# Where the row matmuls of the second layer norm stand, and where the squares that they read are kept

## Chip, cores and metric

The kernel runs on all 8 cores of one Trainium2 chip, one sequence of the batch on each core, with the same weights on all. The time is in device microseconds of the slowest core. Most executions agree within 0.3%. Before the change: median 324.97 us of 3 runs (324.45 to 325.07).

## What is computed

Input x is (8, 2048, 1024) in f32. A gated linear recurrence on a layer-normed input is added to it, then a soft mixture of 8 experts on the layer norm of that.

```
x = x + attn(layernorm(x));  x = x + ffn(layernorm(x))

attn(x): h = x / max(norm(x), 1e-12) * sqrt(1024) * gamma
         q, kv, a = split(h @ w_qkva.T);  a = sigmoid(a)
         y_t = a_t * y_(t-1) + kv_t        # over the tokens
         return q * y
ffn(x):  gate = softmax(x @ Wg + bg)       # 8 experts
         h = relu(x @ W1[e] + b1[e])       # 1024 -> 128
         return sum_e gate_e * (h @ W2[e] + b2[e])
```

## The kernel before

**Tiling.** The 2048 tokens are worked in four chunks of 512 (NCH = 4, TC = 512). Activations lie with the channels on the 128 partitions, as 8 tiles (KC = 8) of 128 channels by 512 tokens.

**Phases.** `phase_a(c)` (L637), called A(c) here, runs 8 groups, one for each tile j of channels: three projections of 8 matmuls each (L653; a, kv, q), a sigmoid on ScalarE after the first (L660), the scan over the tokens on VectorE after the second (L666), the product with q after the third (L675), then the residual sum into `xb`, on GpSimd for chunks 1 to 3 (L689). The five PSUM banks of the ring are taken in turn. `phase_f(c)` (L719), called F(c), runs the 8 experts' first layers (L743, 8 matmuls each, eviction L746), then 8 output tiles (L762, eviction L765). Ahead of every four of them `open_quad` (L727) puts four matmuls of 32 rows (L733), which need four banks of the ring to be free. The order is A(0), A(1), F(0), A(2), F(1), A(3), F(2), F(3).

**Hooks.** Every engine works off its own queue in the order in which the program was written. The side work is put between the groups by a dictionary of hooks: key (j, 0), (j, 1), (j, 2) is the place after the first, second, third projection of group j in a phase A; ("h", e) the place after expert e and ("y", d) the place after output tile d in a phase F.

**The second layer norm (LN2).** It isn't applied to the tokens; its sums and the gate's logits are computed as rows. For tile k of chunk c, `cs_step(c, k)` (L384) makes on ScalarE a bf16 copy of the residual (L391, into `pb`) and its square (L392, into one of four buffers `sqr`). `rows_step(c, k)` (L396) multiplies four tiles, two matmuls each (L404: with `wgx` for the gate and the mean, with `sele` for the squares), each with weights 32 columns wide and so on a quarter of the array's columns, into one PSUM bank of chunk parity (`psR`). `rows_out` (L411) copies the rows to SBUF, `fwd_transposes` (L416) turns them so that tokens lie on partitions, `ln2_small` computes scale and softmax in small VectorE operations, and `back` turns the result and spreads it over the partitions by DMA.

**Where it stands.** `stat_hooks` (L811) puts cs_step for tiles 0 to 6 at (k + 1, 2) of the chunk's own phase A, and rows_step for tiles 0 to 3 at (5, 0) of it. `ln2_hooks` (L819) puts cs_step for tile 7, rows_step for tiles 4 to 7 with rows_out, the transposes and the small steps at the places p of a later phase: for chunks 0, 1 and 2 the phase A of the next chunk (A_PLACES, L826), for chunk 3 the phase F(2) (F_PLACES).

**Neighbours.** In A(1) the w1 sums stand at (5, 0), behind the row block (L609, 16 matmuls with 32-column weights, and L614 on VectorE) and at (6, 0) and (6, 1) (L623, L628 to L631); their pieces lie in the first halves of `xn`. The LN1 statistics of chunk 2 (L265, L268 on VectorE) stand at (5, 2), (6, 2), (7, 1) and (7, 2) of A(1), those of chunk 3 at the same places of A(2). `xn` holds the normed tokens of the next chunk; ScalarE writes it at ("h", 4) and ("h", 5) of a phase F (L297), and DMAs turn it at ("h", 7) (L329). The head of chunk 0 turns on TensorE.

Of the kernel before, what the change touches and what calls it, by code (L numbers as in the profile page):

```python
# [11 lines left out]
AF = mybir.ActivationFunctionType  # L12
# [3 lines left out]
KC = 8  # L16
# [3 lines left out]
TC = 512  # L20
# [69 lines left out]
def build_program():  # L90
# [14 lines left out]
    with stack:  # L105
# [4 lines left out]
        wgx = sb("wgx", [128, KC, 32], BF16)  # L110
        w1b = sb("w1b", [128, E, 128], BF16)
        b2p = sb("b2p", [128, D], BF16)
        sele = sb("sele", [128, 32], BF16)
# [14 lines left out]
        xn = sb("xn", [128, NT, D], BF16)  # L128
# [3 lines left out]
        NSQ = 4  # L132
# [75 lines left out]
        sc_i = {"i": 0}  # L208
        sc_free = [None] * NSC
        as_free = [None] * 2  # L210
        sq_i = {"i": 0}
        sq_free = [None] * NSQ
        psR_free = [None, None]
        gro_free = [[], []]
# [124 lines left out]
        def ln2_small(psT_tok):  # L339

            tmv = tm[:].rearrange("p t (r m) -> p t r m", m=32)
            r4 = lambda ap: ap.unsqueeze(2).broadcast_to([128, NT, 4])
            r48 = lambda ap: ap.unsqueeze(2).broadcast_to([128, NT, 4, E])
            bc = lambda ap: ap.unsqueeze(2).broadcast_to([128, NT, E])
            t0 = DVE.do(lambda e: e.tensor_reduce(
                tmi[:], psT[:].rearrange("p (t g m) -> p t m g", g=4, m=32)[:, :, 0:10, :], AX.X, ALU.add), psT_tok)
            st["psT"] = t0
            t = DVE.do(lambda e: e.tensor_tensor(aa[:], tmi[:, :, 8], tmi[:, :, 8], ALU.mult), t0)  # L350
            t = DVE.do(lambda e: e.tensor_tensor(vv[:], tmi[:, :, 9], aa[:], ALU.subtract), t)
            t = DVE.do(lambda e: e.tensor_scalar(vv[:], vv[:], 0.0, 1e-5, ALU.max, ALU.add), t)
            u = DVE.do(lambda e: e.tensor_tensor(u8[:], wgs[:].unsqueeze(1).broadcast_to([128, NT, E]),
                                                 tmi[:, :, 8:9].broadcast_to([128, NT, E]), ALU.mult), wgs_tok)
            u = DVE.do(lambda e: e.tensor_tensor(s8[:], tmi[:, :, 0:8], u8[:], ALU.subtract), u)
            yield
            for r in newton(vv, t, r2[:]):
                yield
            t = DVE.do(lambda e: e.tensor_tensor(s8[:], s8[:], bc(r2[:]), ALU.mult), r, u)
            t = DVE.do(lambda e: e.tensor_tensor(s8[:], s8[:], bgr[:].unsqueeze(1).broadcast_to([128, NT, E]),  # L360
                                                 ALU.add), t, bg_t)
            t2 = DVE.do(lambda e: e.tensor_reduce(aa[:], s8[:], AX.X, ALU.max), t)
            t = DVE.do(lambda e: e.tensor_tensor(s8[:], s8[:], bc(aa[:]), ALU.subtract), t2)  # L363
            yield
            ex = ACT.do(lambda e: e.activation(u8[:], s8[:], AF.Exp), t)  # L365
            s = DVE.do(lambda e: e.tensor_tensor(vv[:], vv[:], r2[:], ALU.mult), r)
            h = DVE.do(lambda e: e.tensor_copy(hi2[:, :, 0], tmi[:, :, 8]))
            h2 = DVE.do(lambda e: e.tensor_copy(hi2[:, :, 1], vv[:]), s)
            for col, src in ((16, 0), (18, 0), (19, 1), (21, 1)):
                DVE.do(lambda e, col=col, src=src: e.tensor_copy(tmv[:, :, :, col], r4(hi2[:, :, src])),  # L370
                       h2, st["tm"])
            DVE.do(lambda e: e.tensor_tensor(tmv[:, :, :, 17], r4(tmi[:, :, 8]), r4(hi2[:, :, 0]), ALU.subtract), h2)
            DVE.do(lambda e: e.tensor_tensor(tmv[:, :, :, 20], r4(vv[:]), r4(hi2[:, :, 1]), ALU.subtract), h2)
            yield
            s = DVE.do(lambda e: e.tensor_reduce(aa[:], u8[:], AX.X, ALU.add), ex)
            s = DVE.do(lambda e: e.reciprocal(bb[:], aa[:]), s)
            s = DVE.do(lambda e: e.tensor_tensor(u8[:], u8[:], bc(bb[:]), ALU.mult), s)
            DVE.do(lambda e: e.tensor_copy(tmv[:, :, :, 0:8], r48(u8[:])), s, st["tm"])
            st["sm"] = DVE.do(lambda e: e.tensor_tensor(
                tmv[:, :, :, 8:16], r48(u8[:]), r2[:].unsqueeze(2).unsqueeze(3).broadcast_to([128, NT, 4, E]),  # L380
                ALU.mult), s)
            yield


        def cs_step(c, k):

            b = sq_i["i"] % NSQ
            sq_i["i"] += 1
            prior = {0: None, 1: C[0].get("pe_q"), 2: C[0].get("pe_h1"), 3: C[1].get("pe_h1")}[c]
            src = xb[c % 2][:, k, :]  # L390
            t1 = ACT.do(lambda e: e.activation(xbf_of[c][:, k, :], src, AF.Copy), C[c]["x2"][k], prior)  # L391
            t2 = ACT.do(lambda e: e.activation(sqr[b][:], src, AF.Square), C[c]["x2"][k], sq_free[b])  # L392
            C[c]["xbf"][k] = t1
            C[c].setdefault("cs", {})[k] = (b, t1, t2)

        def rows_step(c, k):  # L396


            bank = c % 2
            for kk in range(k - 3, k + 1):  # L400
                n = 2 * (kk % 2)
                b, t1, t2 = C[c]["cs"][kk]
                for w, src, tok in ((wgx[:, kk, :], xbf_of[c][:, kk, :], t1), (sele[:], sqr[b][:], t2)):
                    t = PE.do(lambda e, n=n, kk=kk, w=w, src=src: e.matmul(  # L404
                        psR[bank][32 * n:32 * n + 32, :], w, src, start=(kk < 2), stop=(kk > KC - 3)),
                        tok, psR_free[bank] if k == 3 else None, wg_t, ms["sele"])
                    n += 1
                sq_free[b] = t
            C[c]["rows"] = t

        def rows_out(c):  # L411
            t = ACT.do(lambda e: e.activation(rowsb[:], psR[c % 2][:], AF.Copy), C[c]["rows"], st["rowsb"])
            psR_free[c % 2] = t
            C[c]["rowsb"] = t

        def fwd_transposes(c):  # L416
            for i in range(NT):
                t = PE.do(lambda e, i=i: e.matmul(psT[:, i * 128:(i + 1) * 128], rowsb[:, i * 128:(i + 1) * 128],  # L418
                                                  ident[:], start=True, stop=True, is_transpose=True),
                          C[c]["rowsb"], st["psT"], id_t, tick=(i == NT - 1))  # L420
            st["rowsb"] = t
            C[c]["fwd"] = t
# [371 lines left out]
        def add(hooks, key, fn):  # L794
            hooks.setdefault(key, []).append(fn)

        def slices(hooks, gen_fn, keys):

            box = {}

            def first():
                box["g"] = gen_fn()
                next(box["g"])

            add(hooks, keys[0], first)
            for key in keys[1:]:
                add(hooks, key, lambda: next(box["g"], None))
            add(hooks, keys[-1], lambda: [None for _ in box["g"]])

        def stat_hooks(hooks, c):  # L810

            for k in range(KC - 1):
                add(hooks, (k + 1, 2), lambda k=k: cs_step(c, k))
                if k == 3:
                    add(hooks, (k + 2, 0), lambda k=k: rows_step(c, k))

        def ln2_hooks(hooks, c, p):

            add(hooks, p[0], lambda: cs_step(c, KC - 1))  # L819
            add(hooks, p[1], lambda: rows_step(c, KC - 1))  # L820
            add(hooks, p[1], lambda: rows_out(c))
            add(hooks, p[2], lambda: fwd_transposes(c))
            slices(hooks, lambda: ln2_small(C[c]["fwd"]), p[3:9])
            add(hooks, p[9], lambda: back(c))

        A_PLACES = [(0, 2), (1, 0), (1, 2), (1, 2), (2, 2), (3, 2), (4, 0), (4, 2), (5, 0), (5, 2)]  # L826
        F_PLACES = [("h", 0), ("h", 1), ("h", 2), ("h", 2), ("h", 3), ("h", 4), ("h", 6), ("h", 7), ("y", 0), ("y", 2)]


        hk = {}  # L830
# [18 lines left out]


        hk = {}
        stat_hooks(hk, 1)
        ln2_hooks(hk, 0, A_PLACES)
        add(hk, (5, 0), w1_parts)
# [5 lines left out]
        def norm_hooks(hooks, c):  # L860
            add(hooks, ("h", 0), lambda: ln1_seed(c, 0, NT))
            add(hooks, ("h", 0), lambda: ln1_small(c, 0, NT))
            for n in range(NT):
                add(hooks, ("h", 4 + n // 2), lambda n=n: ln1_norm(c, n))
                add(hooks, ("h", 7), lambda n=n: ln1_turn_dma(c, n))
            for k in range(KC):
                add(hooks, ("y", 4 + k // 4), lambda k=k: ln1_gamma(c, k))

        hk = {}
        norm_hooks(hk, 2)  # L870
        phase_f(0, hk)
        for i in range(NT):
# [6 lines left out]
        phase_a(2, hk)  # L879

        hk = {}
        norm_hooks(hk, 3)
        phase_f(1, hk)

# [3 lines left out]
        phase_a(3, hk)  # L888

        hk = {}  # L890
        ln2_hooks(hk, 3, F_PLACES)
        phase_f(2, hk)
        phase_f(3, {})
# [73 lines left out]
```

How the kernel before makes its waits and increments, by code:

```python
        def run(eng):  # L52
            for s, v in waits:
                eng.wait_ge(s, v)
            ins = fn(eng)
            if tick:
                ins.then_inc(sem, 1)
# [8 lines left out]
        def run(eng):  # L66
            for s, v in waits:
                eng.wait_ge(s, v)
            fn(eng).then_inc(sem, 16)
# [6 lines left out]
        def run(eng):  # L76
            for s, v in waits:
                eng.wait_ge(s, v)
```

## Time and profile before

| | us |
|---|---|
| median of 3 runs | 324.97 (324.45 to 325.07) |
| the profiled execution, as timed | 325.49 |
| its span, slowest core | 323.9 (all cores 321.0 to 323.9) |
| TensorE busy | 313.2 (97%) |
| VectorE busy | 187.8 (58%) |
| ScalarE busy | 94.3 (29%) |
| GpSimd busy | 62.2 (19%) |

The page names engines PE (TensorE matmul), PEld (TensorE weight load), DVE (VectorE), ACT (ScalarE), POOL (GpSimd), SP (SyncE). In the views in order of time a row has start, duration, engine, line, operation, output and inputs with shapes, the number of instructions that were merged into it, and in brackets the idle time of the engine just before it and what ended that. A matmul's duration is its latency; matmuls are pipelined, so what one costs is the distance of starts.

### The profile page before, as it was taken

The page shows a single profiled execution, that of the slowest core. Times are in us where ns is not written, and L with a number is a line of the kernel's source. Part 1 is how long each engine was busy: PE and PEld are TensorE (multiplying, and loading weights), DVE is VectorE, ACT ScalarE, POOL GpSimd, SP SyncE. Part 2 cuts the span into 40 slices and gives each one's busy share as a digit, 9 for nine tenths or more (in the row PEclk, how much of TensorE's full clock was granted, in tenths as well). Part 3 has the DMA queues.
Part 4 walks back from the last instruction along what each step waited for, and adds up shares of the span by engine and source line. Part 5 has one row for each costly group of instructions (what it writes and reads, how often), then busy time and mean ns, then how long its engine had stood idle before and what let it go on. Part 6 is the DMA issues. An engine that isn't in the chain of part 4 may idle for free.

```text
span 323.9 us, 4976 instructions; the slowest of 8 cores (321.0 to 323.9 us)
## 1 busy us (share of the span) xinstructions
PE 313.2 (97%) x1602; PEld 141.6 (44%) x1602; DVE 187.8 (58%) x418; ACT 94.3 (29%) x147; POOL 62.2 (19%) x126
## 2 busy tenths in 40 slices
PE   7699999989999989999999999999999999999996
PEld 3245454454444434444444444444444444444443
DVE  0835387554778994363678784362778346733333
ACT  1472323573245214103236304104235320200000
POOL 4891003311311133001131322001131310000000
PEclk9989999999999999999999999999999999999999
DMA  6999999999993301966900401977000400164023
GB/s 133 206 158 177 220 207 197 223 177 212 207 219 66 132 2 28 168 216 186 274 39 1 131 18 29 170 222 225 10 0 2 144 3 0 51 143 200 0 116 143
DMA packets 21017, 40.93 MB, mean 126 GB/s; under 512 B 11424, under 2 KB 11840, under 8 KB 19968
## 3 DMA queue, kind: packets, MB, share of 16 engines
q1 hardware_dynamic: 16832, 25.87, 28.4%
q0 software_dynamic: 4160, 14.75, 24.9%
q8 instruction: 13, 0.21, 0.3%
q14 instruction: 12, 0.10, 0.1%
HBM read 40.25 MB, written 8.42 MB: 150 GB/s over the span
## 4 chain that ended last, share of the span: by engine, by line
PE 84%; DVE 7%; DMA 3%; issue 3%; ACT 1%; POOL 0%; SPq 0%; DVEq 0%; POOLq 0%; ACTq 0%
PE ps L653 44%; PE ps L743 17%; PE ps L762 17%; DMA xtok<-xt 3%; DVE sc L666 2%; PE ps L733 2%; PE ps L404 1%; PE ps L681 1%; DVE sc L675 1%; DVE bst L265 1%; ACT xn L297 1%; PE ps L710 1%; PE ps L418 1%; PE ps L492 0%; DVE bb L253 0%
## 5 line engine op out<-in xcount | busy, mean ns | idle before, releaser
L653 PE MATMUL ps<-pb,wq 128*128 128x512 bf16 x768 | 170.1, 379 | 0.6 <-DVE pb L524 0.6
L653 PEld LDWEIGHTS ps<-pb,wq 128*128 128x128 bf16 x768 | 74.2, 98 | 90.0 <-issue 4.8
L689 POOL TENSOR_TENSOR xb<-xb,sc 128x512 f32<-128x512 f32 x24 | 30.4, 1268 | 153.6 <-DVE sc L675 114.3
L743 PE MATMUL ps<-pb,w 128*128 128x512 bf16 x256 | 57.0, 380 | 0.0
L762 PE MATMUL ps<-h1g,w 128*128 128x512 bf16 x248 | 55.1, 380 | 0.0
L660 ACT ACTIVATE asig<-ps 128x512 f32<-128x512 f32 x32 | 19.0, 595 | 117.0 <-PE ps L653 98.2
L666 DVE TENSOR_TENSOR_SCAN sc<-asig,carry,ps 128x512 f32<-128x512 f32 x24 | 30.7, 1279 | 30.0 <-PE ps L653 16.6
L765 DVE TENSOR_TENSOR xb<-ps,xb 128x512 f32<-128x512 f32 x31 | 21.4, 691 | 29.6 <-PE ps L762 29.6
L743 PEld LDWEIGHTS ps<-pb,w 128*128 128x128 bf16 x256 | 24.3, 98 | 30.1 <-issue 2.2
L746 DVE SCALAR_TENSOR_TENSOR h1g<-ps,grep 128x512 bf16<-128x512 f32 x32 | 22.1, 692 | 25.9 <-PE ps L743 25.7
L762 PEld LDWEIGHTS ps<-h1g,w 128*128 128x128 bf16 x248 | 23.5, 98 | 29.2 <-issue 2.0
L675 DVE TENSOR_TENSOR sc<-ps,sc 128x512 f32<-128x512 f32 x32 | 22.1, 690 | 5.3 <-PE ps L653 4.6
L391 ACT ACTIVATE pb<-xb 128x512 bf16<-128x512 f32 x32 | 20.0, 625 | 7.5 <-POOL xb L689 7.5
L297 ACT ACTIVATE xn<-xtok,nb,r 128x1024 bf16<-128x1024 f32 x12 | 14.2, 1233 | 25.1 <-POOL nb L293 22.2
L392 ACT ACTIVATE sqr<-xb 128x512 bf16<-128x512 f32 x32 | 19.8, 618 | 0.0
L265 DVE BATCH_NORM_STATS2 bst<-xtok 128x6 f32<-128x512 f32 x24 | 15.7, 684 | 6.3 <-DMA xtok<-xt 6.3
L666 DVE TENSOR_TENSOR_SCAN sc<-asig,ps 128x512 f32<-128x512 f32 x8 | 9.8, 1221 | 14.0 <-PE ps L653 9.6
L463 PE MATMUL ps<-grep 128*128 128x512 bf16 x41 | 11.8, 446 | 1.9 <-DVE grep L190 1.9
L365 ACT ACT_TABLE_LOAD x4 | 5.1, 1283 | 14.0 <-DVE s L363 14.0
L286 POOL TENSOR_TENSOR ya<-ry 128x2 f32<-128x2 f32 (+1 forms) x12 | 2.3, 195 | 30.8 <-DVE ry L278 29.6
L543 POOL DMA_DIRECT2D wq<-wqd x12 | 6.8, 650 | 5.2 <-DMA xtok<-xt 5.2
L463 PEld LDWEIGHTS ps<-grep 128*128 128x128 bf16 x41 | 4.4, 113 | 7.1 <-issue 4.1
(118 smaller groups left out, 172.3 us busy)
## 6 DMA issues: line engine op xcount, KB each, us to landing
xtok<-xt SPq DMA_DIRECT2D x12, 512.0 KB, 10.2
outd<-xb SPq DMA_DIRECT2D x12, 512.0 KB, 4.1
grep<-gscr SPq DMA_DIRECT2D x4, 1024.0 KB, 5.7
xb<-xd SPq DMA_DIRECT2D x8, 512.0 KB, 6.0
wq<-wqd POOLq DMA_DIRECT2D x12, 256.0 KB, 35.3
wq<-wqd POOLq DMA_DIRECT2D x4, 768.0 KB, 21.2
w<-xt POOLq DMA_DIRECT2D x4, 512.0 KB, 32.6
xb<-xd POOLq DMA_DIRECT2D x4, 512.0 KB, 49.3
```

What stands on the lines that cost most here:

```text
L265: t = DVE.do(lambda e, h=h: e.bn_stats(bst[:, i, h, :], tok_of[c][:, i, h * TC:(h + 1) * TC]), xt_t[c][i])
L391: t1 = ACT.do(lambda e: e.activation(xbf_of[c][:, k, :], src, AF.Copy), C[c]["x2"][k], prior)
L392: t2 = ACT.do(lambda e: e.activation(sqr[b][:], src, AF.Square), C[c]["x2"][k], sq_free[b])
L653: mm[i] = PE.do(lambda e, k=k: e.matmul(ps[banks[i]][:], wq[:, j, i, k, :], hbc[:, k, :], start=(k == 0), stop=(k == KC - 1)), h[k] if j = ...
L660: sg = ACT.do(lambda e: e.activation(asig[asl][:], ps[ba][:], AF.Sigmoid), mm[0], as_free[asl])
L666: sn = DVE.do(lambda e: e.tensor_tensor_scan(sc[s][:], asig[asl][:], ps[bk][:], init, ALU.mult, ALU.add), sg, mm[1], sc_free[s], st["carry ...
L675: at = DVE.do(lambda e: e.tensor_tensor(sc[s][:], ps[bq][:], sc[s][:], ALU.mult), mm[2], cy)
L689: x2 = POOL.do(lambda e: e.tensor_tensor(xc[:, j, :], xc[:, j, :], sc[s][:], ALU.add), at, x_t[c][j])
L743: t = PE.do(lambda e, k=k: e.matmul(ps[b][:], w1[:, e_, k, :], xbf_of[c][:, k, :], start=False, stop=(k == KC - 1)), C[c]["xbf"][k] if e_ ...
L746: mt = DVE.do(lambda e: e.scalar_tensor_tensor(h1g[:, e_, :], ps[b][:], 0.0, grep[:, e_, :], ALU.max, ALU.mult), t, C[c]["gi"], st["h1g"])
L762: t = PE.do(lambda e, e_=e_: e.matmul(ps[b][:], w2[:, d, e_, :], h1g[:, e_, :], start=False, stop=(e_ == E - 1)), C[c]["h1g"][e_], w2_t[d ...
L765: o = DVE.do(lambda e: e.tensor_tensor(xc[:, d, :], ps[b][:], xc[:, d, :], ALU.add), t, C[c]["cs"][d][1], C[c]["cs"][d][2])
```

## The change

For chunks 1 to 3 the block of rows_step at (5, 0) of the chunk's own phase A goes away. All sixteen row matmuls (tiles 0 to 7), cs_step for tile 7 and rows_out stand in the next phase F in the order of the phases: F(0) for chunk 1, F(1) for chunk 2, F(2) for chunk 3, cs_step at ("h", 0) and the matmuls and rows_out at ("h", 1). Chunk 0 keeps its two blocks at their places. The transposes, the small steps and `back` stay where they were. As eight squares now live until then, those of tiles 4 to 7 of chunks 1 to 3 go into the second halves of `xn`, and wait on, and then hold, `xn_free`.

```diff
--- before.py
+++ after.py
@@ -208,7 +208,6 @@
         sc_i = {"i": 0}
         sc_free = [None] * NSC
         as_free = [None] * 2
-        sq_i = {"i": 0}
         sq_free = [None] * NSQ
         psR_free = [None, None]
         gro_free = [[], []]
@@ -384,28 +383,34 @@
 
         def cs_step(c, k):
 
-            b = sq_i["i"] % NSQ
-            sq_i["i"] += 1
             prior = {0: None, 1: C[0].get("pe_q"), 2: C[0].get("pe_h1"), 3: C[1].get("pe_h1")}[c]
             src = xb[c % 2][:, k, :]
+            i = k % NSQ
+            if c == 0 or k < NSQ:
+                sq, free = sqr[i][:], sq_free[i]
+            else:
+                sq, free = xn[:, i, TC:2 * TC], xn_free[i]
             t1 = ACT.do(lambda e: e.activation(xbf_of[c][:, k, :], src, AF.Copy), C[c]["x2"][k], prior)
-            t2 = ACT.do(lambda e: e.activation(sqr[b][:], src, AF.Square), C[c]["x2"][k], sq_free[b])
+            t2 = ACT.do(lambda e: e.activation(sq, src, AF.Square), C[c]["x2"][k], free)
             C[c]["xbf"][k] = t1
-            C[c].setdefault("cs", {})[k] = (b, t1, t2)
-
-        def rows_step(c, k):
+            C[c].setdefault("cs", {})[k] = (i, t1, t2, sq)
+
+        def rows_step(c, k, n_tiles=4):
 
 
             bank = c % 2
-            for kk in range(k - 3, k + 1):
+            for kk in range(k - n_tiles + 1, k + 1):
                 n = 2 * (kk % 2)
-                b, t1, t2 = C[c]["cs"][kk]
-                for w, src, tok in ((wgx[:, kk, :], xbf_of[c][:, kk, :], t1), (sele[:], sqr[b][:], t2)):
+                i, t1, t2, sq = C[c]["cs"][kk]
+                for w, src, tok in ((wgx[:, kk, :], xbf_of[c][:, kk, :], t1), (sele[:], sq, t2)):
                     t = PE.do(lambda e, n=n, kk=kk, w=w, src=src: e.matmul(
                         psR[bank][32 * n:32 * n + 32, :], w, src, start=(kk < 2), stop=(kk > KC - 3)),
-                        tok, psR_free[bank] if k == 3 else None, wg_t, ms["sele"])
+                        tok, psR_free[bank] if kk < 4 else None, wg_t, ms["sele"])
                     n += 1
-                sq_free[b] = t
+                if c == 0 or kk < NSQ:
+                    sq_free[i] = t
+                else:
+                    xn_free[i] = t
             C[c]["rows"] = t
 
         def rows_out(c):
@@ -811,20 +816,23 @@
 
             for k in range(KC - 1):
                 add(hooks, (k + 1, 2), lambda k=k: cs_step(c, k))
-                if k == 3:
+                if k == 3 and c == 0:
                     add(hooks, (k + 2, 0), lambda k=k: rows_step(c, k))
 
+        def rows_hooks(hooks, c, p, n_tiles=KC):
+
+            add(hooks, p[0], lambda: cs_step(c, KC - 1))
+            add(hooks, p[1], lambda: rows_step(c, KC - 1, n_tiles))
+            add(hooks, p[1], lambda: rows_out(c))
+
         def ln2_hooks(hooks, c, p):
 
-            add(hooks, p[0], lambda: cs_step(c, KC - 1))
-            add(hooks, p[1], lambda: rows_step(c, KC - 1))
-            add(hooks, p[1], lambda: rows_out(c))
-            add(hooks, p[2], lambda: fwd_transposes(c))
-            slices(hooks, lambda: ln2_small(C[c]["fwd"]), p[3:9])
-            add(hooks, p[9], lambda: back(c))
-
-        A_PLACES = [(0, 2), (1, 0), (1, 2), (1, 2), (2, 2), (3, 2), (4, 0), (4, 2), (5, 0), (5, 2)]
-        F_PLACES = [("h", 0), ("h", 1), ("h", 2), ("h", 2), ("h", 3), ("h", 4), ("h", 6), ("h", 7), ("y", 0), ("y", 2)]
+            add(hooks, p[0], lambda: fwd_transposes(c))
+            slices(hooks, lambda: ln2_small(C[c]["fwd"]), p[1:7])
+            add(hooks, p[7], lambda: back(c))
+
+        A_PLACES = [(1, 2), (1, 2), (2, 2), (3, 2), (4, 0), (4, 2), (5, 0), (5, 2)]
+        F_PLACES = [("h", 2), ("h", 2), ("h", 3), ("h", 4), ("h", 6), ("h", 7), ("y", 0), ("y", 2)]
 
 
         hk = {}
@@ -849,6 +857,7 @@
 
 
         hk = {}
+        rows_hooks(hk, 0, ((0, 2), (1, 0)), 4)
         stat_hooks(hk, 1)
         ln2_hooks(hk, 0, A_PLACES)
         add(hk, (5, 0), w1_parts)
@@ -867,6 +876,7 @@
                 add(hooks, ("y", 4 + k // 4), lambda k=k: ln1_gamma(c, k))
 
         hk = {}
+        rows_hooks(hk, 1, (("h", 0), ("h", 1)))
         norm_hooks(hk, 2)
         phase_f(0, hk)
         for i in range(NT):
@@ -879,6 +889,7 @@
         phase_a(2, hk)
 
         hk = {}
+        rows_hooks(hk, 2, (("h", 0), ("h", 1)))
         norm_hooks(hk, 3)
         phase_f(1, hk)
 
@@ -888,6 +899,7 @@
         phase_a(3, hk)
 
         hk = {}
+        rows_hooks(hk, 3, (("h", 0), ("h", 1)))
         ln2_hooks(hk, 3, F_PLACES)
         phase_f(2, hk)
         phase_f(3, {})
```

## Rows read from the trace of the kernel before

**Rows 1.** The page: TensorE's busy time, and the chain by engine.

```profile
PE 313.2 (97%) x1602; PEld 141.6 (44%) x1602; DVE 187.8 (58%) x418; ACT 94.3 (29%) x147; POOL 62.2 (19%) x126
...
PE 84%; DVE 7%; DMA 3%; issue 3%; ACT 1%; POOL 0%; SPq 0%; DVEq 0%; POOLq 0%; ACTq 0%
```

**Rows 2.** Waits of TensorE, 116 to 323 us: total, times, longest.

```profile
PE ps L733 <- DVE sc L666: 0.9, 1, 0.9
```

**Rows 3.** TensorE in order of time, 98 to 117 us: start, duration, operation.

```profile
98.66 0.39 PE L404 MATMUL ps<-pb,wgx 128*32 128x512 bf16 x1
...
100.07 5.35 PE L653 MATMUL ps<-pb,wq 128*128 128x512 bf16 x24
...
107.42 0.59 PE L623 MATMUL ps<-xn,fold 128*128 128x512 bf16 x2
...
115.90 0.40 PE L733 MATMUL ps<-gro,w1b 32*128 32x512 bf16 x4 [0.93 <-DVE sc L666]
...
116.23 2.12 PE L743 MATMUL ps<-pb,w 128*128 128x512 bf16 x9
```

**Rows 4.** Waits of VectorE, 92.1 to 115.8 us: total, times, longest.

```profile
DVE sc L675 <- PE ps L653: 0.3, 1, 0.3
```

**Rows 5.** VectorE, GpSimd and ScalarE in order of time, 114 to 126 us.

```profile
114.48 1.28 DVE L666 TENSOR_TENSOR_SCAN sc<-asig,carry,ps 128x512 f32<-128x512 f32 x1
...
117.48 0.67 DVE L675 TENSOR_TENSOR sc<-ps,sc 128x512 f32<-128x512 f32 x1
...
118.29 1.27 POOL L689 TENSOR_TENSOR xb<-xb,sc 128x512 f32<-128x512 f32 x1 [3.88 <-DVE sc L675]
...
125.92 4.64 ACT L297 ACTIVATE xn<-xtok,nb,r 128x1024 bf16<-128x1024 f32 x4 [10.26 <-POOL nb L293]
```

**Rows 6.** TensorE in order of time, phase A(2) and the start of F(1).

```profile
145.17 7.07 PE L653 MATMUL ps<-pb,wq 128*128 128x512 bf16 x32
...
152.17 0.39 PE L404 MATMUL ps<-pb,wgx 128*32 128x512 bf16 x1
...
152.40 0.38 PE L404 MATMUL ps<-pb,wgx 128*32 128x512 bf16 x1
...
152.72 3.63 PE L653 MATMUL ps<-pb,wq 128*128 128x512 bf16 x16
...
156.62 17.43 PE L653 MATMUL ps<-pb,wq 128*128 128x512 bf16 x80
...
188.78 7.08 PE L743 MATMUL ps<-pb,w 128*128 128x512 bf16 x32
```

**Rows 7.** TensorE, GpSimd and ScalarE in order of time, start of F(2).

```profile
264.87 0.39 PE L404 MATMUL ps<-pb,wgx 128*32 128x512 bf16 x1
...
262.07 1.26 POOL L689 TENSOR_TENSOR xb<-xb,sc 128x512 f32<-128x512 f32 x1 [3.85 <-DVE sc L675]
...
263.43 0.63 ACT L391 ACTIVATE pb<-xb 128x512 bf16<-128x512 f32 x1 [3.97 <-POOL xb L689]
...
263.96 0.61 ACT L392 ACTIVATE sqr<-xb 128x512 bf16<-128x512 f32 x1
```

**Rows 8.** VectorE and GpSimd in order of time, end of A(2).

```profile
177.09 1.27 DVE L666 TENSOR_TENSOR_SCAN sc<-asig,carry,ps 128x512 f32<-128x512 f32 x1
...
181.78 1.28 DVE L666 TENSOR_TENSOR_SCAN sc<-asig,carry,ps 128x512 f32<-128x512 f32 x1 [0.86 <-PE ps L653]
...
189.97 0.67 DVE L675 TENSOR_TENSOR sc<-ps,sc 128x512 f32<-128x512 f32 x1
...
190.78 1.27 POOL L689 TENSOR_TENSOR xb<-xb,sc 128x512 f32<-128x512 f32 x1 [5.10 <-DVE sc L675]
```

**Rows 9.** Stretches: length, busy time by engine, granted clock (PEclk), DMA share, GB/s.

```profile
14.00:16.00 2.00, 1.43 (x10) 0.95 (x11) 1.69 (x7) 1.23 (x3) 2.00 (x5) 0.70 1.12 133
...
16.00:18.00 2.00, 1.96 (x12) 1.04 (x11) 0.63 (x4) 1.38 (x3) 2.00 (x5) 0.50 1.07 140
...
116.00:120.00 4.00, 4.00 (x22) 1.77 (x21) 3.79 (x9) 0.00 (x0) 1.27 (x1) 1.00 0.00 0
```

## The prediction

> **What bounds the kernel now.** The page comes first: TensorE is busy for 97% of the span [rows 1]. The chain of work that ended last says the same of the order of time: 84% of it is TensorE, 7% VectorE [rows 1]. So a microsecond of TensorE counts wherever TensorE waits for nobody, and the first thing to find is where it does wait. The view of waits, asked for TensorE alone from 116 us to the end, has no entry but the one that ends there: 0.93 us before the first matmul of the first expert phase, phase F(0) [rows 2, 3]. (I write A(c) for the projection phase of chunk c and F(c) for its expert phase; the order is A(0), A(1), F(0), A(2), F(1), A(3), F(2), F(3).) From 115.90 us on the reader is to see one unbroken TensorE stream. Before that point, at the end of A(1), the kernel is bound by VectorE: between 92.1 and 115.8 us it waited for TensorE once, 0.3 us [rows 4], and the time between its instructions is its own issue. It then works off scans, the softmax pieces of chunk 0, the w1 sums and the LN1 statistics without a pause, and its last scan there (114.48 plus 1.28 us) is what TensorE waits for at 115.90 [rows 3, 5].
>
> **How a row block is priced.** A plain matmul of 512 columns starts 0.216 us after the one before it: in A(2), 80 in a row last 17.43 us, the last of them 0.39, so the step is 17.04 / 79 = 0.2157 us [rows 6]. The eight row matmuls start in two groups of four, 152.17 and 152.40, and the next projection starts at 152.72 [rows 6]. The 32 projections before the block start at 145.17, so without it the next would have started at 145.17 + 32 x 0.2157 = 152.07. A block of eight thus costs 0.65 us: two steps of 0.216 (four narrow matmuls run side by side) and 0.22 for going into the narrow shape (0.10) and out of it (0.12). The w1 sums confirm it: 8 row matmuls and 16 of the w1 sums, all of the same narrow shape, go from 98.66 to 100.07 [rows 3], 1.41 us, six steps (1.29) and the way out (0.12), with no further cost between the two kinds. A block of sixteen between full matmuls is then 4 x 0.216 + 0.22 = 1.08 us, and joining two blocks of eight saves 0.22 us.
>
> The Trainium skill has this as a rule (TensorEngine Tiling (Array Packing), Key Properties): changing the tiling mode drains TensorE, changing only the tile doesn't. The trace agrees, with 0.22 us for both changes of a block.
>
> **The change, part by part, on TensorE.** Chunk 0 keeps its two blocks. For chunks 1 to 3 both blocks go into expert 1's place of the next expert phase.
> - A(1) loses the block at 98.66 us. It lies right ahead of the w1 sums, which keep the shape change, so it is worth 2 x 0.216 = 0.43 us. That part of A(1) is bound by VectorE, whose queue doesn't change and waits for nothing of this block. I take the gain as 0: TensorE arrives earlier and waits 1.36 instead of 0.93 us for the same scan [rows 3 to 5]. If the cover were absent it would be 0.43.
> - F(0) gains a block of sixteen, +1.08 us.
> - A(2) loses two blocks, -1.30 us. F(1) gains one of sixteen, +1.08. A(3) loses two, -1.30. F(2) had a block of eight at the same place [rows 7] and now has sixteen, +0.43.
>
> The sum of these is -0.01 us. Two joins save 0.22 us each (chunk 1's saves nothing, since one of its blocks shared the shape change of the w1 sums), and 0.43 us of work are taken from a place where TensorE had time and put into one where it has none.
>
> Does A(2) give its 1.30 us in full? VectorE has almost no idle time in the middle of it: the scan of group 5, at 177.09, started without a wait [rows 8]. The first block (before group 1's second projection) moves everything after it, VectorE too, by 0.65 us, since VectorE waits for TensorE in the groups between. The second block speeds TensorE alone until VectorE waits again, which it did for 0.86 us before the scan at 181.78 [rows 8]. It gives TensorE 0.65 us, so 0.21 us of that idle time is left, and both follow. The five-bank ring lets TensorE run about two groups ahead, so the tight groups don't stop it. Full gain; in A(3), where the LN1 statistics are absent, the more so. The other bound is that 0.65 us is lost in A(2).
>
> **The new wait.** The last of the sixteen needs the square of tile 7, and what makes it was moved along with it: cs_step for tile 7 (a copy and a square on ScalarE) now stands at expert 0 of the same expert phase, not a phase later. Its chain is the last product on VectorE (L675), the residual sum on GpSimd (L689), then copy and square. F(2) shows its pace: GpSimd starts at 262.07, runs 1.26 us, ScalarE copies 0.10 us behind its end at 263.43, squares at 263.96 and ends at 264.57 [rows 7]. From a releasing instruction's end to the matmul is about 0.13 us (115.76 to 115.90 [rows 3, 5]).
> - F(0): the LN1 statistics of chunk 2 stand ahead of the product in VectorE's queue, so it starts at 117.48 only and GpSimd at 118.29, done 119.56 [rows 5]. Copy 119.66, square 120.19 to 120.80, the matmul that waits 120.93. TensorE: first expert matmul 116.23 [rows 3], 16 of them 3.45 us, row block from 119.77, its last group of four due at 119.77 + 3 x 0.216 = 120.42. It stalls 0.5 us.
> - F(1): the product at 189.97 and GpSimd at 190.78 [rows 8], done 192.05, square 192.68 to 193.29, matmul 193.42. TensorE: first expert matmul 188.78 [rows 6], block from 192.33, last group due 192.98. Stall 0.44 us. Both ends of this race move with A(2)'s last group, so the earlier start of F(1) doesn't change it.
> - F(2): the square ended at 264.57 and the block began at 264.87 [rows 7]. No LN1 statistics, no stall, before or after.
>
> Behind the waiting row matmul the whole of expert 2 is queued on TensorE. No row of before shows this stall itself; it is between 0 (should TensorE come to the block later than I count) and 0.5 us a phase, and I take the worked values, +0.94 together. The Trainium skill (TensorE: Matmul & The Clock Gate, Step-by-step: what each phase is for) says that matmuls stay in program order and only weight loads are pulled ahead; by that rule nothing of expert 2 fills the gap. The stream of before has no case of it, but in it too each matmul starts in the order of the program.
>
> **Parts that cost nothing.** ScalarE's copy, square and rows copy leave A(2) and A(3) and enter the expert phases, where it idles 10.26 us before the norms of F(0) [rows 5]. The norms need xn free; they start at 125.92 [rows 5], four microseconds after the block that reads it. The squares in xn's free halves wait for a reader long done (the turning DMAs of the phase before; for chunk 1 the w1 sums, whose last matmuls start at 107.42 [rows 3]; by the order of the program tile 6, the first to need them, hasn't had its last projections by then). No DMA is added, moved or put past another on SyncE or GpSimd. The rows copy is ready a phase before the transposes want it.
>
> **Sum.** -0.01 + 0.94 = +0.93 us. The profiled execution is 323.9 us in span and 325.49 as timed; the same sum gives 326.4 there. It lies 0.5 us over the median of 324.97, and all cores share these phases, so I add the sum to the median: 325.9 us.
>
> **Rivals.**
> - *No stall.* The joined blocks do what they say, the A(1) saving is absorbed, and the squares are in time. Against it: 0.44 and 0.5 us of lateness out of rows that agree in all the three phases. 325.0 us. Chance 0.15.
> - *The joins are kept, faster.* The rule of shape changes taken alone gives 3 x 0.22 = 0.65 us less. Even if TensorE's saving in A(1) reached F(0) and no square were late, the terms give -0.01 - 0.43 = -0.44 us, 324.5 us, since chunk 1 joins nothing. Against it: VectorE's unbroken queue to 115.76 [rows 4, 5]. Chance 0.05.
> - *A stall and a lost gain, slower still.* If VectorE can't follow in A(2)'s groups 5 and 6, where it has 0.21 us left, TensorE waits for its banks at the quad behind A(2) and loses up to 0.65 us of the 1.30: +1.6 us, 326.6 us. It decides from the point where VectorE is over 0.21 us later than counted. Chance 0.07.
> - *The clock.* TensorE idles 1.4 us at the end of A(1) and 0.5 us soon after. The granted clock fell once, to a mean of 0.70 and then 0.50 in the two stretches between 14 and 18 us, that is to the lower level of 1.2 GHz, in the head, where TensorE was busy 1.43 of 2 us; after the wait of 0.93 us at 115 us it stayed at 1.00 [rows 9]. A fall as long as that one (0.6 + 1.0 = 1.6 us lost) would give 327.5 us. Chance 0.03.
>
> **Chances and range.** The forecast, 325.9 us, holds with 0.70; its own range is 325.5 to 326.3. I put the range from 324.9, which takes in the case without a stall, to 326.5. About 0.2% (0.65 us) is what a measurement of this kernel can tell from no change. The forecast's own spread falls partly under that line, so slower 0.70, the same 0.25, faster 0.05.
>
> **What would show it.** In the trace after: 16 row matmuls in F(0), F(1) and F(2), three groups of four 0.22 us apart and in the first two phases a last one about 0.5 us late, released by ScalarE's square; TensorE's wait at the start of F(0) up from 0.93 to about 1.4 us with the same start near 115.9; A(2) and A(3) 1.3 us shorter from first projection to the quad behind them; F(0) 1.5, F(1) 1.5 and F(2) 0.4 us longer. The prediction is wrong if F(0) starts earlier, if the squares are in time, or if A(2) shortens by less than 1.2 us.

## The result, and the profile after

The changed kernel takes 325.56 us (median of 10 runs), the kernel before 324.45 us (median of 10): the ratio is 1.0031, 95% interval 1.0022 to 1.0040, that is 1.0 us slower (0.7 to 1.3); the two medians themselves lie 1.1 us apart. Forecast were 0.93 us.

The span of the profiled execution is 324.4 us, 0.5 us over that of before, and its time 325.93. That difference alone would mislead: before F(0) the changed kernel's profiled core was 0.46 us ahead (its first quad starts at 115.44 where it was 115.90 before [rows 3]), and 0.45 us of that is there already at the first row block of A(1) (76.40 against 76.85), behind a part of the program in which nothing was changed; the spans of the eight cores alone differ by 2.9 us before and 2.2 after. So the comparison goes by phases, by the distance of starts on TensorE. The page of the changed kernel, for the two lines shown of before [rows 1]: TensorE's busy time and the chain by engine.

```profile
PE 312.5 (96%) x1602; PEld 142.0 (44%) x1602; DVE 187.6 (58%) x418; ACT 94.8 (29%) x147; POOL 62.1 (19%) x126
...
PE 84%; DVE 8%; issue 3%; DMA 2%; ACT 2%; POOL 0%; DVEq 0%; ACTq 0%; POOLq 0%
```

They say almost nothing: the change moves work on the engine that bounds both kernels. TensorE in order of time tells where the microsecond is (start, duration, operation): the first row block of A(1), F(0) from its first quad, A(2), F(1), then the first rows of A(3), F(2) and F(3), and the last matmuls. (A quad is the group of four matmuls of 32 rows that `open_quad` puts ahead of every four experts or output tiles.)

```profile
76.40 0.39 PE L406 MATMUL ps<-pb,wgx 128*32 128x512 bf16 x1
...
115.44 0.40 PE L738 MATMUL ps<-gro,w1b 32*128 32x512 bf16 x4 [0.93 <-DVE sc L671]
...
119.33 0.39 PE L406 MATMUL ps<-pb,wgx 128*32 128x512 bf16 x1
...
119.99 0.38 PE L406 MATMUL ps<-pb,wgx 128*32 128x512 bf16 x1
...
120.49 0.38 PE L406 MATMUL ps<-xn,sele 128*32 128x512 bf16 x1
...
120.80 3.63 PE L748 MATMUL ps<-pb,w 128*128 128x512 bf16 x16
...
146.28 10.52 PE L658 MATMUL ps<-pb,wq 128*128 128x512 bf16 x48
...
157.08 31.24 PE L658 MATMUL ps<-pb,wq 128*128 128x512 bf16 x144
...
188.25 0.39 PE L738 MATMUL ps<-gro,w1b 32*128 32x512 bf16 x4
...
192.80 0.38 PE L406 MATMUL ps<-pb,wgx 128*32 128x512 bf16 x1
...
193.24 0.38 PE L406 MATMUL ps<-xn,sele 128*32 128x512 bf16 x1
...
193.54 3.63 PE L748 MATMUL ps<-pb,w 128*128 128x512 bf16 x16
...
219.03 10.52 PE L658 MATMUL ps<-pb,wq 128*128 128x512 bf16 x48
...
261.00 0.39 PE L738 MATMUL ps<-gro,w1b 32*128 32x512 bf16 x4
...
292.10 0.39 PE L738 MATMUL ps<-gro,w1b 32*128 32x512 bf16 x4
...
319.86 1.91 PE L715 MATMUL ps<-h1g,w 128*128 128x256 bf16 x16
```

Read the first block: it starts at 119.33, its last group at 119.99, and three of the four matmuls of that group do start there (the one shown reads `wgx`); the last one, which reads the square of tile 7 out of `xn`, starts at 120.49. Expert 2 follows at 120.80. In F(1) the same: 192.80, 193.24, and 193.54. Where [rows 6] had row blocks inside A(2), the projections now run through (48 and 144 in a row). The same places in the kernel before, as far as [rows 3] and [rows 6] don't have them:

```profile
76.85 0.39 PE L404 MATMUL ps<-pb,wgx 128*32 128x512 bf16 x1
...
188.45 0.40 PE L733 MATMUL ps<-gro,w1b 32*128 32x512 bf16 x4
...
217.71 7.07 PE L653 MATMUL ps<-pb,wq 128*128 128x512 bf16 x32
...
260.99 0.39 PE L733 MATMUL ps<-gro,w1b 32*128 32x512 bf16 x4
...
291.66 0.39 PE L733 MATMUL ps<-gro,w1b 32*128 32x512 bf16 x4
...
319.42 1.91 PE L710 MATMUL ps<-h1g,w 128*128 128x256 bf16 x16
```

From these starts:

| from start to start on TensorE | before | changed | difference | forecast |
|---|---|---|---|---|
| A(1), first row block to first quad of F(0) | 39.05 | 39.04 | -0.01 | 0 |
| F(0), first quad to first projection | 29.27 | 30.84 | +1.57 | +1.58 |
| A(2), first projection to quad | 43.28 | 41.97 | -1.31 | -1.30 |
| F(1) | 29.26 | 30.78 | +1.52 | +1.52 |
| A(3) | 43.28 | 41.97 | -1.31 | -1.30 |
| F(2), quad to the quad of F(3) | 30.67 | 31.10 | +0.43 | +0.43 |
| from the first quad of F(0) to the first of the last 16 matmuls | 203.52 | 204.42 | +0.90 | +0.93 |

What makes tile 7's square, in F(0) (a statistics step of the next chunk and then the product on VectorE, the sum on GpSimd, copy and square on ScalarE), and the square in F(1):

```profile
115.50 1.29 DVE L264 BATCH_NORM_STATS2 bst<-xtok 128x6 f32<-128x512 f32 x2
...
117.02 0.67 DVE L680 TENSOR_TENSOR sc<-ps,sc 128x512 f32<-128x512 f32 x1
...
117.83 1.27 POOL L694 TENSOR_TENSOR xb<-xb,sc 128x512 f32<-128x512 f32 x1 [3.87 <-DVE sc L680]
...
119.19 0.63 ACT L393 ACTIVATE pb<-xb 128x512 bf16<-128x512 f32 x1 [3.99 <-POOL xb L694]
...
119.73 0.61 ACT L394 ACTIVATE xn<-xb 128x512 bf16<-128x512 f32 x1
...
192.48 0.61 ACT L394 ACTIVATE xn<-xb 128x512 bf16<-128x512 f32 x1
```

The square of F(0) ends at 119.73 + 0.61 = 120.34, 0.15 us before the matmul that reads it. The lateness begins with the product at 117.02: tile 7's last projection was done by the time of the quad at 115.44, and VectorE took the statistics first, from 115.50.

The end of A(1), from the same view of TensorE, ahead of the quad at 115.44 shown above:

```profile
112.63 1.89 PE L658 MATMUL ps<-pb,wq 128*128 128x512 bf16 x8 [0.32 <-DVE sc L680]
```

The first quad waits 0.93 us for the same scan, as before [rows 3]; the 0.43 us that TensorE saved are a new wait of 0.32 us one projection earlier, for a bank that VectorE's product still held. A wait in this view begins when the last matmul's 0.38 us are over, 0.16 us behind the next step, so it is shown 0.16 us short between two full matmuls: 0.48 us were lost there, where 0.04 were before (113.07 for 113.03, from a row of 32 projections that starts at 107.85 and lasts 7.12 us).

### The profile page after: what moved, and what is told of

Its sections match the earlier page's. It is cut to its first block, busy times and chain, and to the rows that moved or that the text cites. A ratio compares the mean times of both kernels' runs of the same rounds, so it can differ in the third digit from the quotient of the medians.

```text
span 324.4 us, 4974 instructions; the slowest of 8 cores (322.2 to 324.4 us)
## 1 busy us (share of the span) xinstructions
PE 312.5 (96%) x1602; PEld 142.0 (44%) x1602; DVE 187.6 (58%) x418; ACT 94.8 (29%) x147; POOL 62.1 (19%) x126
## 4 chain that ended last, share of the span: by engine, by line
PE 84%; DVE 8%; issue 3%; DMA 2%; ACT 2%; POOL 0%; DVEq 0%; ACTq 0%; POOLq 0%
PE ps L658 44%; PE ps L748 17%; PE ps L767 17%; DMA xtok<-xt 2%; DVE sc L671 2%; PE ps L738 2%; PE ps L406 1%; ACT xn L296 1%; DVE bst L264 1%; PE ps L686 1%; DVE sc L680 1%; PE ps L715 1%; PE ps L423 1%; DVE bb L252 0%; DVE h1g L633 0%
## 5 line engine op out<-in xcount | busy, mean ns | idle before, releaser
L394 ACT ACTIVATE sqr<-xb 128x512 bf16<-128x512 f32 x20 | 12.4, 618 | 0.0
```

## The experiments

The theory, in three parts that can fall one by one: the two late squares cost 0.94 us (0.50 in F(0), 0.44 in F(1)); the end of A(1) gives nothing back, since VectorE binds it; joins save 0.22 us each and the rest of the move is neutral. The rival explanations are that moving blocks into expert phases costs by itself, that ScalarE's or GpSimd's pace makes the squares late, and that A(1) is bound by something else.

Differences below are from start to start on TensorE, as in the table; a ratio is that to the kernel before with its 95% interval.

**The block one expert later.** Chunks 1 and 2:

```diff
-        rows_hooks(hk, 1, (("h", 0), ("h", 1)))
+        rows_hooks(hk, 1, (("h", 0), ("h", 2)))
...
-        rows_hooks(hk, 2, (("h", 0), ("h", 1)))
+        rows_hooks(hk, 2, (("h", 0), ("h", 2)))
```

> The changed kernel with the sixteen row matmuls of chunks 1 and 2 one expert later (behind expert 2 in place of expert 1, cs_step of tile 7 stays behind expert 0; chunk 3 unchanged). Theory (the changed kernel pays 0.94 us for two late squares and nothing for the blocks): no row matmul is late, F(0) and F(1) are 0.50 and 0.44 us shorter than in the changed kernel (30.84 to 30.3 and 30.78 to 30.3 us from quad to first projection), all else the same, so the time is that of the kernel before, ratio 1.000 (0.999 to 1.001). Rival (the stalls are not what costs; TensorE pays the blocks themselves, or the scattered work): the time stays at 1.003.

Measured: ratio 0.9995 (0.9986 to 1.0004). F(0) 30.35 and F(1) 30.34 us (0.49 and 0.44 less than in the changed kernel), A(2) 41.98, A(3) 41.97; from the first quad to the last 16 matmuls 203.50 us, where the kernel before took 203.52. The whole loss was the two stalls; without them the move is neutral (0.02 us less by phases), as worked out.

**VectorE's order.** The block stays behind expert 1, and the statistics step ahead of tile 7's product goes behind it:

```diff
-            for n, p in enumerate([(5, 2), (6, 2), (7, 1), (7, 2)]):
+            for n, p in enumerate([(5, 2), (6, 2), (7, 2), (7, 2)]):
```

> The changed kernel with one LN1 statistics step (tile 2 of the chunk after, 1.5 us on VectorE) moved from behind the second projection of group 7 to behind the third, in A(1) and A(2): the product of tile 7 stands ahead of it. The row block stays behind expert 1. Theory (the squares are late because VectorE's queue has the statistics ahead of tile 7's product): L680 of tile 7 starts about 1.5 us earlier, the squares are in time, both stalls vanish, ratio to the kernel before 1.000; the first eviction of F(0) and F(1) comes up to 1.5 us later and delays nobody. Rival (ScalarE's or GpSimd's own pace, not VectorE's order): stalls of 0.4 to 0.5 us stay, 1.003.

Measured: 1.0005 (0.9996 to 1.0014), F(0) 30.36 and F(1) 30.35 us. VectorE's product, ScalarE's square, and the row block of F(0) on TensorE:

```profile
115.03 0.69 DVE L680 TENSOR_TENSOR sc<-ps,sc 128x512 f32<-128x512 f32 x1
...
117.77 0.61 ACT L394 ACTIVATE xn<-xb 128x512 bf16<-128x512 f32 x1
...
118.70 0.39 PE L406 MATMUL ps<-pb,wgx 128*32 128x512 bf16 x1
...
119.37 0.38 PE L406 MATMUL ps<-xn,sele 128*32 128x512 bf16 x1
...
119.68 2.55 PE L748 MATMUL ps<-pb,w 128*128 128x512 bf16 x11
```

The product starts 0.22 us behind the first quad (114.81) instead of 1.58 (117.02 against 115.44), the square ends at 118.38, and the block runs without a gap from 118.70 to the expert at 119.68. From the product's end to the square's end it is 2.66 us (115.72 to 118.38), and 2.65 in the changed kernel: ScalarE and GpSimd kept their pace. With the block where it was, the order of VectorE's queue alone decided whether the squares were late.

**Chunks 2 and 3 only.** Chunk 1 keeps both blocks where they were, and its squares the buffers `sqr`; chunk 2's stands behind expert 2:

```diff
-                if k == 3 and c == 0:
+                if k == 3 and c < 2:
...
-        rows_hooks(hk, 1, (("h", 0), ("h", 1)))
...
+        rows_hooks(hk, 1, ((0, 2), (1, 0)), 4)
         stat_hooks(hk, 2)
...
-        rows_hooks(hk, 2, (("h", 0), ("h", 1)))
+        rows_hooks(hk, 2, (("h", 0), ("h", 2)))
```

> The change for chunks 2 and 3 only; chunk 1 keeps its two blocks of the kernel before (the first ahead of the w1 sums in A(1)), and chunk 2's block stands behind expert 2, so that no square is late. Theory: two joins of 0.22 us and nothing else, -0.44 us against the kernel before, ratio 0.9987 (0.998 to 0.9995); TensorE's wait ahead of F(0) is 0.93 us, with none at the last projection of A(1). Rival (a join saves nothing by itself, the 0.22 us are an artefact of how starts are recorded): 1.000. Rival 2 (moving work from A phases to F phases costs by itself): above 1.001.

Measured: 0.9993 (0.9984 to 1.0002), which can't tell 0.9987 from 1.000. The phases can. The first quad, then the first projection of A(2), the quad of F(1), the first projection of A(3), on TensorE:

```profile
115.61 0.40 PE L738 MATMUL ps<-gro,w1b 32*128 32x512 bf16 x4 [0.93 <-DVE sc L671]
...
144.88 7.07 PE L658 MATMUL ps<-pb,wq 128*128 128x512 bf16 x32
...
187.50 0.40 PE L738 MATMUL ps<-gro,w1b 32*128 32x512 bf16 x4
...
217.85 10.52 PE L658 MATMUL ps<-pb,wq 128*128 128x512 bf16 x47
```

F(0) 29.27, A(2) 42.62, F(1) 30.35, A(3) 41.97, F(2) 31.10; the sum from the first quad on is 203.07 us, 0.45 less than before. Two joins, 0.22 us each, and nothing else. So chunk 1 is the one that doesn't pay: with it moved as well (the first experiment) the sum is 0.43 us more.

**The cover at the end of A(1).** The kernel before, without the row block there:

```diff
-                if k == 3:
+                if k == 3 and c != 1:
```

(and the first matmuls of the later block open the sum; chunk 1's gate and LN2 sums come out wrong). Its control does the same with `c != 2`, in A(2).

> The kernel before without the eight row matmuls of tiles 0 to 3 of chunk 1 (at the fifth group of A(1)): that work is left out, chunk 1's gate and LN2 sums lack half the channels. Theory (the end of A(1) is bound by VectorE): F(0) starts no earlier relative to the first row block of A(1) (39.05 us from one to the other), the 0.43 us turn up as TensorE's wait; ratio 1.000. Rival (A(1) is bound by TensorE): 39.05 falls to 38.6, ratio 0.9987.

> The kernel before without the eight row matmuls of tiles 0 to 3 of chunk 2, at the fifth group of A(2): that work is left out, chunk 2's gate and LN2 sums lack half the channels. The control to the same cut in A(1). Theory (A(2) is bound by TensorE, a block of eight costs 0.65 us there): A(2) takes 42.63 in place of 43.28 us, all other phases as before. Rival (VectorE's tight groups 4 and 5 hold A(2)): 42.8 or more.

Measured: without the block in A(1) 1.0003 (0.9994 to 1.0012); on TensorE the first row block of A(1) and the two waits at its end:

```profile
75.92 0.39 PE L404 MATMUL ps<-pb,wgx 128*32 128x512 bf16 x1
...
112.15 1.89 PE L653 MATMUL ps<-pb,wq 128*128 128x512 bf16 x8 [0.32 <-DVE sc L675]
...
114.96 0.40 PE L733 MATMUL ps<-gro,w1b 32*128 32x512 bf16 x4 [0.93 <-DVE sc L666]
```

From 75.92 to 114.96 it is 39.04 us, with the block 39.05. The same work left out of A(2) (its first projection, the 144 that now run through, the quad of F(1)):

```profile
144.45 7.07 PE L653 MATMUL ps<-pb,wq 128*128 128x512 bf16 x32
...
155.90 31.24 PE L653 MATMUL ps<-pb,wq 128*128 128x512 bf16 x144
...
187.08 0.39 PE L733 MATMUL ps<-gro,w1b 32*128 32x512 bf16 x4
```

187.08 - 144.45 = 42.63 us, 0.65 less than 43.28. Eight such matmuls are worth 0.65 us in one phase and 0.01 in the other, where they would be worth 0.43 without VectorE's cover, since the w1 sums behind them keep the shape change. The control was run once and has no interval; the phase lengths of the other runs, equal to 0.01 us where nothing was changed, carry it.

**Behind expert 3, next to a quad.** As the first experiment, with ("h", 3):

> The blocks of chunks 1 and 2 behind expert 3, right ahead of the four matmuls of 32 rows that open the second quad. Theory (every change of the array's tile shape costs about 0.11 us, narrow columns to narrow rows is one such change): one change fewer in F(0) and F(1), 30.24 in place of 30.35 us from quad to first projection each. Rival (a change between two narrow shapes costs as much as both changes over the full shape): 30.35 stays.

Measured, in a single run: F(0) 30.25, F(1) 30.24 us. The block's first and last matmul, the quad and the first matmul of expert 4:

```profile
121.90 0.39 PE L406 MATMUL ps<-pb,wgx 128*32 128x512 bf16 x1
...
122.57 0.38 PE L406 MATMUL ps<-xn,sele 128*32 128x512 bf16 x1
...
122.88 0.39 PE L738 MATMUL ps<-gro,w1b 32*128 32x512 bf16 x4
...
123.21 5.14 PE L748 MATMUL ps<-pb,w 128*128 128x512 bf16 x23
```

From the last group of four (0.01 us ahead of the matmul at 122.57) to the quad it is 0.32 us, a step and 0.10; from the quad to the expert 0.33. Narrow columns to narrow rows is one change, at the 0.10 us of the way from the full shape into the block, and the way back to the full shape is shared. It saves 0.10 us a block.

**Relieving VectorE in A(1).** If the end of A(1) is VectorE's, the time there is to be had by taking work from VectorE, not from TensorE. With chunks 2 and 3 moved as above:

```diff
-            for n, p in enumerate([(5, 2), (6, 2), (7, 1), (7, 2)]):
+            for n, p in enumerate([(6, 2), (7, 1), (7, 2)] if c == 2 else [(5, 2), (6, 2), (7, 1), (7, 2)]):
...
-            add(hooks, ("h", 0), lambda: ln1_seed(c, 0, NT))
-            add(hooks, ("h", 0), lambda: ln1_small(c, 0, NT))
+            if c == 2:
+                add(hooks, ("h", 0), lambda: ln1_bn(c, NT - 1))
+            at = ("h", 2 if c == 2 else 0)
+            add(hooks, at, lambda: ln1_seed(c, 0, NT))
+            add(hooks, at, lambda: ln1_small(c, 0, NT))
```

> The kernel with the change for chunks 2 and 3 only, and VectorE relieved in A(1): the LN1 statistics of chunk 2, tiles 0 to 2, one place later ((6, 2), (7, 1), (7, 2) in place of (5, 2), (6, 2), (7, 1)), tile 3 at (h, 0) of F(0), and the seed and small steps of that norm at (h, 2) in place of (h, 0). Theory (the 0.93 us ahead of F(0) are VectorE's queue, 1.5 us of statistics too long): TensorE waits no more there, A(1) from its first row block to F(0) takes 38.1 us in place of 39.05, and with the two joins the sum is -1.38 us, ratio 0.9958 (0.995 to 0.998). Rival (another engine, or the rest of VectorE's queue, binds right behind): a wait of 0.3 us or more stays or turns up in F(0), ratio 0.998 or above.

Measured: 0.9979 (0.9967 to 0.9990), inside the expected range but for another reason than expected. A(1) took 38.69 us (75.87 to 114.56), not 38.1. VectorE's two new gaps in the w1 sums, its last scan, and TensorE's wait:

```profile
105.05 0.69 DVE L633 TENSOR_TENSOR h1g<-ps,h1g 128x512 f32<-128x512 f32 x1 [0.75 <-PE ps L628]
...
109.71 0.43 DVE L635 CAST h1g<-h1g 128x512 bf16<-128x512 f32 x1 [0.47 <-DVE h1g L633]
...
113.14 1.28 DVE L671 TENSOR_TENSOR_SCAN sc<-asig,carry,ps 128x512 f32<-128x512 f32 x1
...
114.56 0.40 PE L738 MATMUL ps<-gro,w1b 32*128 32x512 bf16 x4 [0.62 <-DVE sc L671]
```

1.5 us of work less bought 0.36: VectorE now had to wait 0.75 us for TensorE's w1 sums and idled another 0.47 us ahead of a cast in the second of them (L635), which it did not do there in the kernel with chunks 2 and 3 moved alone. Then it was late again with what stood behind them, one more statistics step among it. What caused the 0.47 us the view does not show; it names only the instruction before. The rival was right here: another engine and the rest of VectorE's queue bind right behind. The same relief with all three chunks moved:

> All three chunks moved (blocks of chunks 1 and 2 behind expert 2) with the same relief of VectorE in A(1). Theory: the cover under which chunk 1's block of A(1) was free is gone, so moving it out now gives its 0.43 us: A(1) from its first row block to F(0) 37.7 us, F(0) 30.35, A(2) 41.97; the sum is that of the run with chunks 2 and 3 alone, ratio 0.9958. Rival (the block out of A(1) still gives nothing): 38.1 us and 0.43 us more than that run.

Measured: 0.9973 (0.9964 to 0.9981). A(1) 38.42 us (75.46 to 113.88), F(0) 30.34, A(2) 41.98. TensorE at the first quad:

```profile
113.88 0.40 PE L738 MATMUL ps<-gro,w1b 32*128 32x512 bf16 x4 [0.78 <-DVE sc L671]
```

Chunk 1's block out of A(1) now gives 0.27 us of its 0.43 (38.69 to 38.42): TensorE comes to the w1 sums earlier, and VectorE's wait for the first of them falls from 0.75 to 0.30 us. A wait of 0.78 us is left and VectorE still binds. Neither of the two expectations was met in full; the cover is gone in part. From the first quad on it is 203.49 us, 0.42 more than with chunk 1 left alone, so by phases this version is 0.15 us behind the last one, which the ratios don't show (their intervals overlap).

**Both statistics steps out.** All three chunks moved, blocks of chunks 1 and 2 behind expert 3; the norms of chunk 3 stay as they were (that branch isn't shown):

```diff
-            for n, p in enumerate([(5, 2), (6, 2), (7, 1), (7, 2)]):
+            for n, p in enumerate([(7, 1), (7, 2)] if c == 2 else [(5, 2), (6, 2), (7, 1), (7, 2)]):
...
+            if c == 2:
+                add(hooks, ("h", 0), lambda: (ln1_seed(c, 0, 2), ln1_small(c, 0, 2)))
+                add(hooks, ("h", 1), lambda: ln1_bn(c, 2))
+                add(hooks, ("h", 3), lambda: (ln1_norm(c, 0), ln1_norm(c, 1), ln1_bn(c, 3)))
+                add(hooks, ("h", 3), lambda: (ln1_seed(c, 2, NT), ln1_small(c, 2, NT)))
+                add(hooks, ("h", 5), lambda: (ln1_norm(c, 2), ln1_norm(c, 3)))
```

> All three chunks moved, the blocks of chunks 1 and 2 behind expert 3 and so right ahead of a quad, and VectorE relieved of both statistics steps that stood before its last scan of A(1): of chunk 2's LN1 statistics, tiles 0 and 1 at (7, 1) and (7, 2) of A(1), tile 2 behind expert 1 and tile 3 behind expert 3 of F(0), seeds and small steps in two halves, norms of tiles 0 and 1 behind expert 3. Theory (what is left of TensorE's wait ahead of F(0), 0.78 us in the run with all chunks moved and one step relieved, is the second statistics step in VectorE's queue): the wait is gone, A(1) from its first row block to F(0) 37.7 us in place of 38.42, F(0) and F(1) 30.25 us; against the kernel before -1.35 + (203.29 - 203.52) = -1.6 us, ratio 0.995 (0.994 to 0.997). Rival (the later norms, transposing DMAs or VectorE's queue in F(0) bind in turn): F(0) or the start of A(2) longer by 0.3 us or more, ratio 0.997 or above.

Measured: 322.98 us against 324.49, ratio 0.9955 (0.9941 to 0.9968): faster than the kernel before by about 1.5 us, and than the changed one. TensorE, and then VectorE's last scan of A(1):

```profile
106.14 7.07 PE L658 MATMUL ps<-pb,wq 128*128 128x512 bf16 x32
...
113.14 0.39 PE L738 MATMUL ps<-gro,w1b 32*128 32x512 bf16 x4
...
143.38 6.85 PE L658 MATMUL ps<-pb,wq 128*128 128x512 bf16 x31
...
111.66 1.28 DVE L671 TENSOR_TENSOR_SCAN sc<-asig,carry,ps 128x512 f32<-128x512 f32 x1 [0.62 <-PE ps L658]
```

No wait is left at the first quad, and none anywhere on TensorE from 72 us on; VectorE's last scan of A(1) now waits 0.62 us for TensorE instead, so the end of A(1) is no longer VectorE's. A(1) takes 37.57 us (75.57 to 113.14), F(0) 30.24, A(2) 41.98. The gain in A(1) is 1.48 us, not the 1.35 expected. In the kernel before the last eight projections start at 113.07, so without a wait the quad would have started at 113.07 + 8 x 0.2157 + 0.10 = 114.90, and it did at 115.90: 1.00 us lost where 0.93 are shown. That, the 0.04 of the bank and the 0.43 of the block are 1.47. From the first quad on the gain is 0.23. Together 1.71 us by phases; the medians give 1.5 (1.0 to 1.9).

## Why the prediction was right

Forecast were 325.9 us, +0.93 on a median of 324.97; measured are 325.56 on a median of 324.45, +1.0 (0.7 to 1.3). The absolute time is 0.3 us lower because the kernel before came out 0.5 us lower in the larger set of runs.

- *The price of a block* (0.65 for eight, 1.08 for sixteen, 0.22 for a join) held to 0.01 us: in the phases of the changed kernel, as work left out of A(2), and as two joins alone. The step 0.2157 us, read from a row of 80, was exact enough to subtract with. The Trainium skill (TensorEngine Tiling (Array Packing), Key Properties) says that a change of tiling mode drains TensorE; the trace agrees for narrow columns to narrow rows too, with 0.10 us.
- *No gain in A(1)* was right, by the work left out there, 39.04 against 39.05 us. (F(0) does start earlier in the profiled execution, 115.44 against 115.90, which the prediction names as a sign of being wrong; but from the first row block of A(1) on nothing of that was won.) Where the wait would show was wrong: I had 1.36 us at the quad, and the view shows 0.93 there and 0.32 at the last projections. VectorE's lateness reached TensorE through two banks in turn, the one that the product frees and then the one that the scan frees. The step that failed is only the place of the wait; the sum didn't hang on it.
- *The late squares* were forecast as 0.5 and 0.44 us and measured as 0.50 (119.99 to 120.49) and 0.44 (192.80 to 193.24); moving either end of the race, the block or VectorE's product, takes both away. The order in which rows of an engine's queue stand ahead of a dependent step was what mattered, and the page of before doesn't show it; [rows 5] and [rows 8] do, and the forecast was worked out from them.
- *A(2) in full*: 41.97 us, 1.31 less. VectorE's wait before the scan of group 6 fell from 0.86 to 0.22 us (0.21 forecast), so it was near, but didn't bind.
- *The clock* stayed at 1.00 on the profiled core from 72 us to the end.

The rivals fell: no stall (the stalls are in the trace), faster by the joins alone, a lost gain in A(2), the clock.

## What to carry to other kernels

On a kernel bound by one engine, moving its work is worth what the two places are worth: out of a stretch where the engine waits for another it gives nothing, and into a full stretch it costs all. When a consumer is moved earlier relative to its producer, follow the producer's whole queue back, with what merely stands ahead of it there; one step of 1.5 us on VectorE that had nothing to do with the squares turned a neutral change into a slower one. And where a wait names an engine, take work from that engine: eight matmuls less bought 0.01 us there, two statistics steps less 1.0. The first of the two alone bought only 0.36, since a wait of VectorE for TensorE came up behind it.

## What the runs showed that I had not expected

TensorE's waits are shown short of what they cost, since a matmul's duration of 0.38 us reaches 0.16 us past the next step of 0.216: in the changed kernel 0.32 us shown cost 0.48, and ahead of a quad, where the change of shape is hidden in the wait, 0.93 cost 1.00 in the kernel before. And phases bound by TensorE repeat to 0.01 or 0.02 us between executions and cores (A(3) 41.97 or 41.98 in all eight runs that have it without row blocks), so a difference of 0.1 us that no median here could show can be read from one profile, if starts are subtracted within a phase.
